# Three attention layers on one core: score units grouped by two over both row halves, self masks split, PV in whole blocks

### What is the reference?

```python
# layer 0, query x, keys and values ctx
scores = jnp.einsum('bhqd,bhkd->bhqk', q, k) / jnp.sqrt(jnp.float32(D_K))
scores = jnp.where(j < i, scores, NEG_INF)
attn = jax.nn.softmax(scores, axis=-1)
attn = attn.at[:, :, 0, :].set(0.0)
attn_out = jnp.einsum('bhqk,bhkd->bhqd', attn, v).transpose(0, 2, 1, 3).reshape(b, s, d) @ Wo + bo
x = layer_norm(query + attn_out, ln1_g, ln1_b)
out = layer_norm(x + jax.nn.relu(x @ W1 + b1) @ W2 + b2, ln2_g, ln2_b)
# layer 1, the self attention (mask B x 1 x S x S), and layer 2, the attention to ctx (mask B x 1 x 1 x S)
scores = jnp.einsum('bhqd,bhkd->bhqk', q, k) / jnp.sqrt(jnp.asarray(D_K, q.dtype))
scores = jnp.where(mask == 0, jnp.asarray(-1000000000.0, scores.dtype), scores)
attn = jax.nn.softmax(scores, axis=-1)
x = _layernorm(tgt + _mha(tgt, tgt, tgt_mask, ...), ln1_g, ln1_b)
x = _layernorm(x + _mha(x, enc_output, src_mask, ...), ln2_g, ln2_b)
x = _layernorm(x + _linear(jax.nn.relu(_linear(x, ffn_w1, ffn_b1)), ffn_w2, ffn_b2), ln3_g, ln3_b)
```

### What was edited?

Two units of the same kind that lie in different row halves now make a group (`unit`, `groups`): `t_group` writes two units of S^T and `s_group` two units of S, alternating between the halves; a slot has 6 or 8 groups of each kind instead of 12 or 16 pairs. The SELF mask of S^T is added by four matmuls over 64 rows for each group, two in each half, in place of two over 128 rows; the SELF mask of S leaves TensorE, and DVE adds it while it takes the maxima, with one `tensor_tensor_reduce` for each head (four for a group) in place of one `tensor_reduce` for each unit (two for a group). S has two banks and S^T three. PV is issued in four blocks of eight matmuls, the transposes of the SELF mask become sixteen of 64 columns in another bank, and the steps of everything else are new.

```diff
--- before.py
+++ after.py
@@ -57,11 +57,9 @@
 AT = {
-    "units_t": (0, 32), "units_s": (0, 32),
-    "pv": [(10, 11), (18, 19), (26, 27), (1, 2)],
-    "turn": (21, 4), "o": 6, "heads": 9, "wo": 13, "stats": 14, "z": 20,
-    "x": 0, "up": (5, 8), "down": (12, 14), "t_stats": 15, "t_z": 23,
-    "mask_q": 10, "mask": 17, "in": 20, "qk": 24, "v": 28,
+    "pv": [17, 21, 2, 5], "turn": (22, 6), "o": 10, "heads": 14, "wo": 18, "stats": 20, "z": 24,
+    "x": 1, "up": (9, 13), "down": (19, 21), "t_add": 22, "t_stats": 24, "t_z": 27,
+    "mask_q": 20, "mask": 27, "in": 24, "qk": 27, "v": 30,
 }
@@ -85,27 +83,33 @@
     return 4 * (h // 8) + h % 4
+def unit(l, u):
+    group, f = divmod(u, 2)
+    if l != CAUSAL:
+        return group % 2, 4 * (2 * (group // 4) + f) + 2 * (group // 2 % 2), 2
+    quad, v = 2 * (group // 3) + f, group % 3
+    return (1, 4 * quad, 4) if v == 0 else (0, 4 * quad + 2 * (v - 1), 2)
 def t_unit(l, u):
-    if l != CAUSAL:
-        return u % 2, 2 * (u // 2), 2, 0
-    quad, v = divmod(u, 3)
-    return (1, 4 * quad, 4, P) if v == 0 else (0, 4 * quad + 2 * (v - 1), 2, 0)
+    tile, h0, heads_n = unit(l, u)
+    return tile, h0, heads_n, P if heads_n == 4 else 0
 def s_unit(l, u):
-
-    if l != CAUSAL:
-        return u % 2, 2 * ((u // 2) ^ 2), 2, TOKENS
-    quad, v = divmod(u, 3)
-    quad ^= 1
-    return (0, 4 * quad, 4, P) if v == 0 else (1, 4 * quad + 2 * (v - 1), 2, TOKENS)
-
-
-def units(n, step, between):
-    first, last = between
-    return [u for u in range(n) if step == first + u * (last - first) // n]
+    tile, h0, heads_n = unit(l, u)
+    return (1 - tile if l == CAUSAL else tile), h0, heads_n, P if heads_n == 4 else TOKENS
+def groups(l, step):
+    n = UNITS[l] // 2
+    return [j for j in range(n) if step == j * STEPS // n]
 class Signals:
@@ -161,10 +165,11 @@
...
-        sm_k = ring("sm_k", RING, [P, TILES, TOKENS], bf16)
+        sm_k = ring("sm_k", RING, [P, TILES, 2, TOKENS], bf16)
...
+        masked = ring("masked", 2, [P, 2, TOKENS])
...
@@ -195,7 +200,7 @@
...
-        S_BANK, T_BANK = bank[0:3], bank[3:5]
+        S_BANK, T_BANK = bank[0:2], bank[2:5]
         O_BANK, OUT_BANK, TAIL_BANK = bank[5:8]
...
@@ -395,77 +400,78 @@
                 return ident_h[p0:p0 + HALF, HALF * (1 - part):HALF * (1 - part) + P]
-            def pair(tt, ut, ts, us):
...
+            def beside(n, lists):
+                return [mms[n] for mms in lists if n < len(mms)]
+            def t_group(t, j):
+                l, r, n = layer(t), t % RING, S_BASE[t] + 2 * j
+                half_groups = UNITS[l] // 4
+                if j % half_groups == 0:
+                    pe.wait_ge(max_in[r][j // half_groups], 32 * round_of(t))
+                if j == 0 and l == SELF:
+                    pe.wait_ge(*mask_act.upto(t, "copy"))
+                if n >= 2:
+                    pe.wait_ge(p_ready.sem, n - 1)
+                masks, scores = [], []
+                for f in range(2):
+                    kt, h0, heads_n, q0 = t_unit(l, 2 * j + f)
+                    dst, p0, qs = T_BANK[(n + f) % 3], HALF * f, TOKENS - q0
+                    rows = dst[:, :].rearrange("p (h q) -> p h q", h=heads_n)
                     if l == SELF:
...
+                        masks.append([(rows[:, :, :], half_ident(p0, part),
+                                       sm_k[r][p0:p0 + HALF, kt, part:part + 1, :]
+                                       .broadcast_to([HALF, heads_n, TOKENS])) for part in range(2)])
                     if l == CAUSAL:
...
+                        masks.append([(rows[:, :, first:last], half_ident(p0, part),
+                                       causal_k[p0:p0 + HALF, part:part + 1, first:last]
+                                       .broadcast_to([HALF, heads_n, last - first]))
+                                      for part, first, last in ((1, 0, P), (0, 0, HALF))])
+                    scores.append([(dst[:, e * qs:(e + 1) * qs],
+                                    stacks[r][p0:p0 + ROWS_T, slot_of(h0 + e), 1, kt * P:(kt + 1) * P],
+                                    stacks[r][p0:p0 + ROWS_T, slot_of(h0 + e), 0, q0:TOKENS],
+                                    e == heads_n - 1) for e in range(heads_n)])
+                for part in range(2):
+                    for dst, lhs, rhs in beside(part, masks):
+                        nc.tensor.matmul(dst, lhs, rhs, start=(part == 0), stop=False, skip_group_check=True)
+                for e in range(4):
+                    for dst, lhs, rhs, last in beside(e, scores):
+                        mm = nc.tensor.matmul(dst, lhs, rhs, start=(l == CROSS), stop=(l == CROSS or last),
+                                              skip_group_check=(l != CROSS))
+                        if last:
+                            mm.then_inc(t_written.sem, 1)
+            def s_group(t, j):
+                l, r, n = layer(t), t % RING, S_BASE[t] + 2 * j
+                if j == 0:
+                    pe.wait_ge(stacked[r], stacked_by(t))
+                if n >= 2:
+                    pe.wait_ge(s_read.sem, n)
+                masks, scores = [], []
+                for f in range(2):
+                    qt, h0, heads_n, keys = s_unit(l, 2 * j + f)
+                    dst, p0 = S_BANK[(n + f) % 2], HALF * f
                     if l == CAUSAL:
...
+                        rows = dst[:, :].rearrange("p (h k) -> p h k", h=heads_n)[:, :, keys - P:keys]
+                        masks.append([(rows[:, :, first:last], half_ident(p0, part),
+                                       causal_q[p0:p0 + HALF, part:part + 1, first:last]
+                                       .broadcast_to([HALF, heads_n, last - first]))
+                                      for part, first, last in ((0, 0, P), (1, HALF, P))])
+                    scores.append([(dst[:, e * keys:(e + 1) * keys],
+                                    stacks[r][p0:p0 + ROWS_S, slot_of(h0 + e), 0, qt * P:(qt + 1) * P],
+                                    stacks[r][p0:p0 + ROWS_S, slot_of(h0 + e), 1, 0:keys],
+                                    e == heads_n - 1) for e in range(heads_n)])
+                for part in range(2):
+                    for dst, lhs, rhs in beside(part, masks):
+                        nc.tensor.matmul(dst, lhs, rhs, start=(part == 0), stop=False, skip_group_check=True)
                 for e in range(4):
...
+                    for dst, lhs, rhs, last in beside(e, scores):
+                        mm = nc.tensor.matmul(dst, lhs, rhs, start=(l != CAUSAL), stop=(l != CAUSAL or last),
+                                              skip_group_check=(l == CAUSAL))
+                        if last:
+                            mm.then_inc(s_written.sem, 1)
             def stacked_by(t):
@@ -481,22 +487,21 @@
                 mm.then_inc(max_turned.sem, 1)
                 last_read["out"] = max_copied.upto(t, g)
-            def pv(t, i, kt):
+            def pv(t, i):
                 l, r = layer(t), t % RING
-                if kt == 0:
-                    if i == 0:
-                        pe.wait_ge(*prep_dve.upto(t, "v"))
-                        if t > 0:
-                            pe.wait_ge(*o_copied.upto(t - 1, "o"))
-                    pe.wait_ge(*p_ready.upto(t, (i + 1) * UNITS[l] // 4 - 1))
-                q0 = P if (kt == 1 and l == CAUSAL) else 0
-                for g in range(4):
-                    mm = nc.tensor.matmul(
-                        O_BANK[32 * g:32 * g + 32, (i // 2) * TOKENS + q0:(i // 2 + 1) * TOKENS],
-                        v_window(r, kt, 4 * i + g), p_sb[:, kt, 4 * i + g, q0:TOKENS],
-                        start=(i == 0 and kt == 0), stop=(i == 3 and kt == 1), skip_group_check=True)
-                if kt == 1:
-                    mm.then_inc(pv_done.sem, 1)
+                if i == 0:
+                    pe.wait_ge(*prep_dve.upto(t, "v"))
+                    if t > 0:
+                        pe.wait_ge(*o_copied.upto(t - 1, "o"))
+                pe.wait_ge(*p_ready.upto(t, (i // 2 + 1) * UNITS[l] // 2 - 1))
+                for kt in range(TILES):
+                    q0 = P if (kt == 1 and l == CAUSAL) else 0
+                    for g in range(4):
+                        mm = nc.tensor.matmul(
+                            O_BANK[32 * g:32 * g + 32, (i // 2) * TOKENS + q0:(i // 2 + 1) * TOKENS],
+                            v_window(r, kt, 4 * i + g), p_sb[:, kt, 4 * i + g, q0:TOKENS],
+                            start=(i == 0 and kt == 0), stop=(i == 3 and kt == 1), skip_group_check=True)
+                mm.then_inc(pv_done.sem, 1)
             def out_turn_o(t):
                 bank_free("out")
@@ -555,15 +560,18 @@
                     last_read["tail"] = tail_dve.upto(t, "add")
             def prep_mask(t):
-                bank_free("tail")
+                bank_free("out")
                 pe.wait_ge(*mask_dve.upto(t, "bias"))
-                for kt in range(TILES):
```

(104 more changed lines are left out.)

### What did one profiled run look like?

One profiled execution on the slowest core, in us unless ns is written; L12 is line 12 of the kernel. 1 busy time (PEld: TensorE's weight loads), 2 busy tenths in 40 slices (PEclk: granted clock), 3 DMA queues, 4 the chain that ended last, 5 costly groups with the idle time before them and its releaser, 6 DMA issues.

```text
span 590.0 us, 12566 instructions
## 1 busy us (share of the span) xinstructions
PE 509.4 (86%) x4752; PEld 252.1 (43%) x4752; DVE 358.5 (61%) x784; ACT 297.4 (50%) x617; POOL 256.6 (43%) x518
## 2 busy tenths in 40 slices
PE   3499899999999999999898898997789888888963
PEld 2254455555555443433333333333344444443443
DVE  5765667766774656556555555567567677666231
ACT  2015555555654455455455545556565665666511
POOL 8313537555743435352333423424454464435431
PEclk9999999999999999999999999999899999999775
DMA  7513231332232030312213022022122312300000
GB/s 234 131 38 75 57 65 41 64 56 55 48 55 64 23 56 20 55 29 49 51 21 56 16 43 51 12 53 50 35 36 50 61 31 51 56 11 12 11 3 15
DMA packets 49754, 28.61 MB, mean 48 GB/s; under 512 B 3472, under 2 KB 49312, under 8 KB 49568
## 3 DMA queue, kind: packets, MB, share of 16 engines
q1 hardware_dynamic: 49696, 27.82, 22.9%
HBM read 7.29 MB, written 1.05 MB: 14 GB/s over the span
## 4 chain that ended last, share of the span: by engine, by line
PE 70%; DVE 12%; ACT 10%; issue 3%; POOL 1%; SPq 1%; DMA 1%; POOLq 0%; ACTq 0%; DVEq 0%
PE bank L494 15%; PE bank L465 14%; PE bank L551 5%; PE bank L414 5%; ACT p_sb L657 5%; PE bank L541 5%; PE bank L460 5%; PE bank L585 4%; PE bank L513 4%; DVE neg_max L744 4%; PE bank L441 4%; PE bank L593 3%; PE bank L525 2%; DVE stacks L277 2%; PE bank L506 2%
## 5 line engine op out<-in xcount | busy, mean ns | idle before, releaser
L744 DVE TENSOR_REDUCE neg_max<-bank 128x2 f32<-128x512 f32 (+1 forms) x352 | 238.7, 687 | 175.7 <-PE bank L465 173.3
L657 ACT ACTIVATE p_sb<-bank 128x512 f32<-128x512 f32 x352 | 208.5, 598 | 220.0 <-PE bank L465 218.3
L465 PE MATMUL bank<-stacks 52*128 52x256 bf16 (+3 forms) x1536 | 149.0, 269 | 5.1 <-DVE neg_max L744 3.0
L494 PE MATMUL bank<-p_sb,v_sb 128*32 128x256 f32 (+1 forms) x1536 | 114.0, 381 | 4.7 <-ACT p_sb L657 4.1
L897 POOL CAST max_part<-neg_max 128x16 bf16<-128x16 f32 x48 | 9.5, 198 | 233.7 <-DVE neg_max L744 233.7
L465 PEld LDWEIGHTS bank<-stacks 52*128 52x128 bf16 (+1 forms) x1536 | 57.5, 96 | 97.2 <-issue 66.5
L494 PEld LDWEIGHTS bank<-p_sb,v_sb 128*32 128x32 f32 x1536 | 33.1, 109 | 42.6 <-issue 24.3
L414 PE MATMUL bank<-sm_k,ident_b 128*128 128x512 bf16 x128 | 49.4, 386 | 0.0
L441 PE MATMUL bank<-sm_q,ident_b 128*128 128x512 bf16 x128 | 48.6, 380 | 0.0
L460 PE MATMUL bank<-causal_q,ident_h 64*128 64x256 bf16 (+1 forms) x192 | 40.5, 298 | 9.0 <-DMA stacks<-qk_part 5.6
L541 PE MATMUL bank<-x_t,w_sb 128*128 128x256 f32 x128 | 39.3, 433 | 6.1 <-ACT hid_t L683 5.4
(11 more groups left out here) (93 smaller groups left out, 611.3 us busy)
## 6 DMA issues: line engine op xcount, KB each, us to landing
stacks<-qk_part SPq DMA_DIRECT2D x288, 64.0 KB
sm_int<-self_mask SPq DMA_DIRECT2D x8, 256.0 KB, 2.8
w_sb<-w SPq DMA_DIRECT2D x3, 512.0 KB, 9.6
stacks<-max_rows SPq DMA_DIRECT2D x96, 6.0 KB
row<-bias_row SPq DMA_DIRECT2D x1, 1152.0 KB, 7.4
xs<-x SPq DMA_DIRECT2D x8, 128.0 KB, 2.3
ctx_in<-ctx SPq DMA_DIRECT2D x8, 128.0 KB, 2.7
out<-x SPq DMA_DIRECT2D x8, 128.0 KB, 1.8
```

The lines of the kernel that those rows point to most:

```text
L465: mm = nc.tensor.matmul(dst, lhs, rhs, start=(l == CROSS), stop=(l == CROSS or last), skip_group_check=(l == CAUSAL))
L494: mm = nc.tensor.matmul(O_BANK[32 * g:32 * g + 32, (i // 2) * TOKENS + q0:(i // 2 + 1) * TOKENS], v_window(r, kt, 4 * i + g), p_sb[:, kt, ...
L657: nc.scalar.activation(p_sb[:, kt, h0:h0 + heads_n, q0:TOKENS], T_BANK[(S_BASE[t] + u) % 2][:, :].rearrange("p (h q) -> p h q", h=heads_n) ...
L744: nc.vector.tensor_reduce(neg_max[t % 2][:, qt, h0:h0 + heads_n], S_BANK[(S_BASE[t] + u) % 3][:, :].rearrange("p (h k) -> p h k", h=heads_ ...
```

### How long did it take before?

| | before |
|---|---|
| time, median of 3 runs | 593.34 us (591.71 to 599.87) |
| profiled execution | 591.77 us, span 590.0 us |
| granted TensorE clock, mean | 0.972 of full speed |
| TensorE matmuls (PE) busy | 509.4 us, 86% |
| VectorE (DVE) busy | 358.5 us, 61% |
| ScalarE (ACT) busy | 297.4 us, 50% |
| GpSimd (POOL) busy | 256.6 us, 43% |
| chain that ended last | PE 70%, DVE 12%, ACT 10%, issue 3% |

### Faster or slower?

The kernel now needs 6.3% less time.

The changed kernel takes 556.61 us (median of 4, 555.35 to 558.25) where the kernel before took 596.61 us beside it; the ratio is 0.937, with a 95% interval of 0.9316 to 0.9424. It is faster by 6.3%. The ratio is taken over fast executions alone and is therefore not the quotient of these two medians. The profiled execution took 555.35 us, span 553.6 us, against a span of 590.0 us: 36.4 us less.

What follows compares the result with a forecast made beforehand. The prediction took TensorE to bound the kernel, with DVE limiting the SELF slots after the change. About 33 us saved in SELF slots and 22 elsewhere made 55, less about 10 for exposed waits: 548 us, range 522 to 582.

Steps and rivals of the forecast that it cites:

- The forecast's main reason: Whole kernel: TensorE bounds it; in the SELF stretch PE is busy 167 of 180 us and DVE only 103.
- DVE was forecast to limit the SELF slots at 20.5 us: SELF slots: DVE needs 13.6 + 3.1 + 3.2 = 19.9 us, so a slot ends near 20.5 instead of 24.6 us.
- 13.6 us for the 32 masked maxima: DVE in a SELF slot: 32 new operations, priced like a 256-column PSUM add of 0.425 us, take 13.6 instead of 11.0 us.
- The 0.4 us of DVE's idle time for each group: SELF slots: two S banks refilled only when both are read leave DVE idle about 0.4 us for each group.
- 33 us: Eight SELF slots: ending near 20.5 instead of 24.6 us each saves about 33 us in all.
- The forecast 22 us of the other layers: Slots of other layers: each saves 6 to 8 times two changes, 1.2 to 1.6 us, about 22 us over 16 slots.
- The 10 us set aside for coarser waits: Whole kernel: about 10 us taken off the saving of 55 us for waits that the coarser groups expose.

### Why was the prediction right in sum, and where its steps missed?

The forecast was 548 us within 522 to 582, and the change made the kernel 6.3% faster, 556.6 us. A slot is the time from one item's copy of the attention output O to the next, a SELF slot one in which the scores S of the self attention layer are computed: by number, slots 1 to 6 are CAUSAL, 7 to 14 SELF (7 to 9 with a feed-forward part beside the scores), 15 to 17 CROSS without a feed-forward part and 18 to 23 CROSS with one. The forecast's main reason holds: TensorE's own work bounded the SELF slots, and the change takes that work away. The eight of them went from 200.5 to 162.7 us, 37.8 us less, in a span that fell by 36.4 us. All that the other slots, the start and the end did adds up to 1.4 us more: the first copy of O came 7.1 us later, the six slots with CAUSAL scores lost 0.4 us, the three with CROSS scores and no feed-forward part lost 8.1, the six behind them took 3.5 more, and the end 0.6 less.

**The main cause is the SELF mask of S, taken off TensorE, together with the rest of the new order of TensorE's work.** With that mask put back on TensorE the kernel took 578.3 us (ratio 0.977 to the kernel before, against 0.937), and a SELF slot without a feed-forward part 21.9 us instead of 18.2. So of the 5.75 us that such a slot lost, 3.8 hang on the mask and 2.0 on the rest of the change; taken from the other end, the mask alone in the kernel before is worth 2.7 us at full clock, and the rest 3.1. The grain is seen in the timeline: two units of each kind took 1.72 us in pairs, with a 128-row mask matmul of 0.22 us for every unit and a change of form, between 128-row and 52-row work, before and behind the scores, and take 0.98 us in a group. A mask of 512 columns took 0.22 us with like work behind it and 0.32 with 52-row work behind it, so a change of form costs about 0.1 us, by an estimate from these two rows. The Trainium skill, TensorEngine Tiling (Array Packing), Key Properties, says that a change of the tiling mode drains TensorE; these rows agree in that the change costs time. The S^T mask in 64-row parts is hardly a cause: with it over 128 rows again the slot took 0.3 us more and the kernel 555.0 us, within the spread. Grouping, PV in whole blocks and the new steps were not taken apart, so their shares of the rest are not shown.

**DVE was forecast to limit the SELF slots at 20.5 us, and it did not.** The forecast counted 13.6 us for the 32 masked maxima, from the 0.425 us that a PSUM add of 256 columns lasts. The duration was right (0.421 us), but a duration is not the cost: one starts 0.345 us after the other, so that they take 11.0 us. That is still 1.3 us more of DVE's time than with plain maxima (14.5 us busy in a slot, against 13.2 with the mask back on TensorE; 14.8 against 13.5 with the mask alone moved in the kernel before), but DVE has idle time for it in a slot of 18.2 us. The 0.4 us of DVE's idle time for each group came (13.6 us in four slots, 3.4 in each), but in it DVE waits for TensorE, which is busy for 17.0 of the 18.2 us, and the two banks do not hold the slot: with a third S bank it took 18.3 us. The SELF slots therefore ended at 18.2, not 20.5 us, where there was no feed-forward part beside them. Where there was, they took 22.9 to 24.7 us. That the mean of the eight, 20.3 us, is so near the forecast 20.5 is luck, and since the eight took 25.1 us each before, and not 24.6, they gained 37.8 instead of 33 us.

**The forecast 22 us of the other layers came to 5: most of the freed work turned into waits.** A CAUSAL slot's PE busy time fell from 19.2 to 17.7 us, as forecast, but its length stayed at 20.0 us: in four such slots PE waited 9.2 us instead of 3.8, most for the scaled heads (4.3 us) and for the Q and K projections (3.7). The new order has DVE take two maxima ahead of scaling the heads. With the transposes of O issued one step earlier that wait shrank to 0.6 us, slots 2 to 4 took 18.9 to 19.5 us and the kernel 550.5 us. This shows that this order of the steps held up the slot by 0.6 to 1.2 us, and that it was not fixed at 20.0 us by a chain through other engines. The CROSS slots without a feed-forward part gained more than was forecast for them, 8.1 us over three. The six behind them took 3.5 us more in sum; in the first four of them PE waited 10.4 us for DVE's maxima. So the forecast counted 17 us too much here and 5 too little in the SELF slots, and set 10 us aside, which brought its gain of 45 us near the measured 36.4 us of the span. That it came so near is in part luck.

**The 10 us set aside for coarser waits were of the right kind, but too small for the start and for slots 7 to 9**, the SELF slots with a feed-forward part beside them. Between 24 and 50 us, for the most part of which only the first item's scores S run, PE waited 9.8 us for DVE to empty two banks, where it waited 3.3 with three banks and single units. Of the 9.8 us 5.05 are one wait while DVE still wrote constants; the repeated handovers of two banks are 4.8. The first copy of O came 7.1 us later. In slot 8 DVE waited 1.15 us for GpSimd's inverse deviation, took 1.46 us for the step behind it, and only then freed both S banks, so that TensorE idled 2.1 us. With that step two places later these three slots took 64.5 instead of 71.8 us, the slot behind them 2.4 us more, and the kernel 546.1 us; with three S banks and two for S^T they took 66.0 and the kernel 545.8. In both the three slots ran at a granted clock of 1.00 instead of 0.93. So the coarse wait for both banks and the step's place both act on the same stall.

**The granted clock was in no term.** Behind that idle time of 2.1 us it is 0.50 of full speed for 3.3 us, 1.2 GHz in place of 2.4, and PV's 16 records take 1.86 instead of 1.00 us by starts. Its greatest effect is in a kernel that is not the change: with the DVE mask alone in the kernel before, a SELF slot at full clock took 21.2 us instead of 23.9, but from slot 12 to slot 17 the clock was 0.64 to 0.92 in the mean, and the kernel ended at 585.7 us, 1.1% faster. What the fall cost there is estimated from its slots as (71.4 - 63.7) + (70.5 - 58.8) = 19.4 us. So the mask alone gave 1.1%, the rest alone 2.3%, and both 6.3%; by that estimate the mask alone would have given 4.4% at full clock, so that the clock accounts for about the whole difference. No run shows this directly. The Trainium skill, TensorE: Matmul & The Clock Gate, What's actually happening, says that the clock has two states and that how busy the engine has lately been chooses between them. The two levels are in these traces; what exactly tips it is not shown by them, since slots 10 and 11 of that kernel have the same two idle times, of 1.0 and 1.1 us, as slot 12, and the clock falls in slot 12 only. The clock has a part in the late start too: it was 0.66 in the mean from 50 to 60 us in the profiled execution of the change, and 1.00 in another one with the same instructions up to there. In that one the first copy of O came at 64.5 us instead of 68.2. So about 3.6 of the 7.1 us are TensorE's speed in that one execution, and about 3.5 the change; a third S bank takes 1.3 of these away.

What stays open: which part of the new order, apart from the mask, gives how much; what tips the clock; why the last CROSS slots lost; and how far the CAUSAL slots would fall with the wait for the Q and K projections gone as well, which was not tried.

### What carries over to other kernels?

Price a mask by which engine does it and not by its arithmetic: here a matmul that only added a mask cost TensorE 0.22 us for 512 columns, as much as two score matmuls of 256 columns in each row half, and DVE added the same mask inside the reduction that it does anyway for 1.3 us a slot that it had idle. Price an operation of a busy stream by the distance between starts and not by its duration. When an engine's work is cut, waits behind it that had just been covered can come out, so look for each step whose result is asked for within the time saved, and move the step; here one such move took 6 us off the whole and another 10 us, part of both being the clock at the start. Fewer, larger handovers through PSUM save changes of form but need a bank more, or the reader's queue must hold nothing slow between them.

### What did the runs show of the hardware that was not expected?

- `tensor_tensor_reduce` over 256 PSUM columns with a bf16 mask shows as an operation of 421 ns and an accumulator read of 84 ns, and yet four of them start 345 ns apart. Plain maxima over 512 columns last 0.69 us each; in pairs of the changed kernel two last 1.29 us together, so they start 0.60 us apart, while seven in a row in the kernel before last 4.89 us, so they start 0.70 us apart. Two masked operations cost 0.69 us.
- In the second of two idle times of about 1 us the granted clock fell to 0.50 in one slot, and not in the two slots before it with the same instructions and the same idle times; that slot and the two behind it then show a mean clock of 0.86.
- The rows give a granted clock of 1.00 from 24 to 50 us, and yet the same eight score matmuls over 128 columns took 0.43 us by starts at 46.4 us in the changed kernel's execution and 0.22 us at 45.5 us in that of the kernel with the norm's step moved.
- The same DVE operation on 128x128 f32, the second step of a norm, lasts 0.34 us in the mean in the attention part (48 times) and 0.68 us in the feed-forward part (32 times). In slot 8 GpSimd was idle beside the first and worked beside the second; whether that is the reason was not tried.
- Eight records of PV in two blocks of 0.57 us become 16 in one block of 1.00 us: by an estimate from these two, eight records cost 0.43 us, and a block some 0.14 us besides.
